# Second self-attention of the second layer in a five-term form, with new instruction orders

### What is the reference?

```python
norm_X = _layernorm(input_features, norm1_w, norm1_b)      # context, 77 rows
norm_F_L = _layernorm(query_feature, norm2_w, norm2_b)     # output of the first layer, 256 rows
attended = _attention(norm_F_L, norm_X, norm_X, scale)
h = gelu(attended @ fc1_w.T + fc1_b)                       # 4 features
cross_attended = h @ fc2_w.T + fc2_b                       # back to 256 features
norm_cross = _layernorm(cross_attended, norm3_w, norm3_b)
self_attended = _attention(norm_cross, norm_cross, norm_cross, scale)
skip_connect = cross_attended + gamma1 * self_attended
return norm_F_L + gamma2 * skip_connect
```

### What does the change do?

Every row of `cross` is now kept as its five weights, `feat` = (4 GELU outputs, 1). The variance of a row is a quadratic form of `feat` with a 5x5 matrix, and so are the scores (`forms`, 11 rows of 5, made once at the start from the centred, folded rows of w5 = fc2_w and fc2_b: steps km, fold, kt, kg). Per element: GpSimd applies the forms (hv: nine dependent instructions; xs: seven in four stages) and writes both sides of the score product, stacked as high and low parts along the contraction (20 of 65 columns, and a row for the shift). The transposes (xT), scores (s2), maxima (DVE), their transpose into the shift row (mT2), and the score product the other way round with the shift inside (e2) follow; one exponential writes the probabilities already in the layout that the next product needs. That product (u2) gives 5 weighted sums and the denominator. `feat` and the normalised sums are stacked in high and low parts (fs), turned (fT), and one fp32r product with `mix` per 128 rows (f2) gives the whole skip connection, which VectorE adds to `nF*n2w`. In the first half the softmax is no longer normalised before its product: the h4 product is turned round, with a column of ones, and divided afterwards. Layer-norm statistics of `cross`, nCT, p2T, pv2 and two additions and one product of 256 features on GpSimd are gone. All orders are new.

```diff
     "pool": """
-        hi.0@-1 pm.0@7 lnstat.nf@-2 hi.1@-1 bC@-3 ms.sa@2 hi.2@-1 hi.3@-1 hi.4@-1 lnstat.nc@-2 hi.5@-1 fold@1 lnstat.nx@-1 bF@-2 hi.6@-1 hi.7@-1 ms.mlp@0
-        pm.1@2 ms.ca@1
+        ms.mlp@-5 ms.ca@-4 bF@-7 lnstat.nf@-6 fold@1 pm.2@7 pm.0@18 hi.0@-5 ms.sa@-2 fs@-7 hi.1@-5 lnstat.nx@-5 hi.2@-5 hi.3@-5 hv@-6 pm.1@-2 hi.4@-5 hi.5@-5
+        xs@-6 hi.6@-5 hi.7@-5
     "pe": """
...
+        pv.sa.3@0 E.ca.0@-1 E.ca.1@-1 dnp.2@-2 dnp.3@-2 gu.6@-2 gu.7@-2 E.ca.2@-1 E.ca.3@-1 pv.ca.0@-1 xT@-3 S.sa.0@1 S.sa.1@1 pv.ca.1@-1 dnp.4@-2 s2@-3
+        wo.sa@0 v.sa@1 dnp.5@-2 S.sa.2@1 S.sa.3@1 dnp.6@-2 dnp.7@-2 wo.ca@-1 nXT@-2 S.sa.4@1 S.sa.5@1 mT2@-3 S.sa.6@1 v.ca@0 T.mlp@-1 e2@-3 S.sa.7@1 T.ca@0
+        gu.0@-1 maxT.sa@1 gu.1@-1 qk.ca@0 E.sa.0@1 u2@-3 gu.2@-1 E.sa.1@1 E.sa.2@1 gu.3@-1 nFT@-2 E.sa.3@1 E.sa.4@1 pv.sa.0@1 fT@-3 sc@-2 f2@-3 E.sa.5@1
+        pv.sa.1@1 E.sa.6@1 S.ca.0@0 pv.sa.2@1 S.ca.1@0 E.sa.7@1 pT@-2 dnp.0@-1 S.ca.2@0 S.ca.3@0 h4@-2 dnp.1@-1 T.sa@2 maxT.ca@0 gu.4@-1 qk.sa@2 gu.5@-1 kg@9
+        cT.ca@1 kt@17
...
+            def fold(n):
+                if at_first(n):
+                    pool.wait_ge(s_mask, 6)
+                    pool.wait_ge(s_bc, 4 * 16)
+                    tt = nc.gpsimd.tensor_tensor
+                    tt(w_mean[:], w_mean[:], is_u[:], ALU.mult).then_inc(s_fold, 1)
+                    tt(g1_r, g1_r, g2_r, ALU.mult).then_inc(s_fold, 1)
+                    pool.wait_ge(s_fold, 2)
+                    tt(wm, w5_sb[:], wide(w_mean), ALU.subtract).then_inc(s_fold, 1)
...
+            def spread(n):
...
+                tt(prod[:], feat[:, :, 0:RANK].unsqueeze(2).to_broadcast(four), forms[:, 0:FEAT].unsqueeze(1).to_broadcast(four), ALU.mult).then_inc(done.sem, 1)
+                pool.wait_ge(done.sem, done.at(n, 1))
+                tt(pair[:], prod[:, :, :, 0:2], prod[:, :, :, 2:4], ALU.add).then_inc(done.sem, 1)
...
+                tt(crs[:], cvar[:], half_neg[:], ALU.pow).then_inc(done.sem, 1)
...
+            def h4(n):
...
+                nc.vector.reciprocal(rZ[:], ps[:, :, FC]).then_inc(S["hz"].sem, 1)
...
+                nc.vector.tensor_tensor(hpre[:], ps[:, :, 0:FC], rZ[:].unsqueeze(2).to_broadcast([P, QT, FC]), ALU.mult).then_inc(S["hz"].sem, 1)
...
             def h4(n):
...
                 ps = mfill(n, "h4")
-                mm(ps[0:HALF + FC, 0:T], xf[:], lpT, start=True, stop=True).then_inc(S["h4"].sem, 1)
+                for q in range(QT):
+                    last = mm(ps[:, q * RANK:(q + 1) * RANK], lpT[:, q * P:(q + 1) * P], xf[:], start=True, stop=True)
+                last.then_inc(S["h4"].sem, 1)
+            def t_sides(n):
+                pe.wait_ge(S["xs"].sem, S["xs"].at(n, 7))
+                ps = mfill(n, "xT")
+                for side in range(2):
+                    for q in range(QT):
+                        last = nc.tensor.transpose(ps[0:TURN, side * T + q * P:side * T + (q + 1) * P], sides[:, q, side, :], ident[:])
+            def s2(n):
+                pe.wait_ge(S["xTe"].sem, S["xTe"].at(n, 1))
+                ps = mfill(n, "s2")
+                for q in range(QT):
+                    last = mm(ps[:, q * T:(q + 1) * T], sidesT[:, 1, q * P:(q + 1) * P], sidesT[:, 0, :], start=True, stop=True)
+            def mT2(n):
...
+                    last = nc.tensor.transpose(ps[0:TURN, q * P:(q + 1) * P], smax[:, q:q + TURN], ident[:])
+            def e2(n):
...
+                    last = mm(ps[:, kt * T:(kt + 1) * T], sidesT[:, 0, kt * P:(kt + 1) * P], sidesT[:, 1, :], start=True, stop=True)
+            def u2(n):
...
+                        last = mm(ps[:, q * (RANK + 1):(q + 1) * (RANK + 1)], sp2[:, kt, q * P:(q + 1) * P], keys[:, kt, :], start=(kt == 0), stop=(kt == QT - 1))
+            def t_stack(n):
...
+                    last = nc.tensor.transpose(ps[0:TURN, q * P:(q + 1) * P], stack[:, q, :], ident[:])
             def f2(n):
...
-                    mm(ps[:, q * D:(q + 1) * D], g_r[:, q * P:(q + 1) * P], fc2_hi[:], start=True, stop=False)
-                    last = mm(ps[:, q * D:(q + 1) * D], g_r[:, q * P:(q + 1) * P], fc2_lo[:], start=False, stop=True)
+                    last = mm(ps[:, q * D:(q + 1) * D], stackT[:, q * P:(q + 1) * P], mix[:], start=True, stop=True)
...
-            def t_nC(n):
-                pe.wait_ge(S["nc", "cen"].sem, S["nc", "cen"].at(n, QT))
-                transposes(n, "nCT", "nCTmm", nC, QT, P, C)
-
-            def s2(n):
...
-                    for c in range(C):
-                        last = mm(ps[:, q * T:(q + 1) * T], nCT[:, c, q * P:(q + 1) * P], nCT[:, c, :], start=(c == 0), stop=(c == C - 1))
-            def t_p2(n):
-                pe.wait_ge(S["sp2"].sem, S["sp2"].at(n, QT))
-                transposes(n, "p2T", "p2Tmm", sp2, QT, P, QT)
-            def pv2(n):
...
-                    for kt in range(QT):
-                        last = mm(ps[:, q * D:(q + 1) * D], p2T[:, kt, q * P:(q + 1) * P], nC[:, kt, :], start=(kt == 0), stop=(kt == QT - 1))
```

More of the change, by code:

```diff
@@ L90 @@
 MAX_AHEAD = max(a for e in STEPS for _, a in STEPS[e])
-FIRST, LAST = 2 - MIN_AHEAD, B - 1 - MAX_AHEAD
-MRING_STEPS = ("gu", "nFT", "nXT", "sc", "pT", "h4", "f2", "nCT", "s2", "p2T", "pv2")
+ONCE = ("wl", "ls", "lb", "ws", "fc", "pm", "fold", "km", "kt", "kg")
+FIRST, LAST = 2 - MIN_AHEAD, B - 1 - max(a for e in STEPS for step, a in STEPS[e] if step[0] not in ONCE)
+MRING_STEPS = ("gu", "nFT", "nXT", "sc", "pT", "h4", "xT", "s2", "mT2", "e2", "u2", "fT", "f2")
 def users(engine, wanted):
@@ L155, in build @@
         NORM_AT = {"sa": 0, "ca": 1, "mlp": 2}
-        bc = sb("bc", [P, KEPT, D])
+        n2w_b = sb("n2w_b", [P, D])
         FOLDED = {"sa_wq": "sa", "sa_wk": "sa", "sa_wv": "sa", "ca_wq": "ca", "gate": "mlp", "up": "mlp"}
         fc1t_sb = sb("fc1t_sb", [P, C, FC])
[L159 to L162, removed]
+        fc1b_sb = sb("fc1b_sb", [SKV, FC])
+        forms = sb("forms", [P, FEAT + 1, RANK])
+        mix = sb("mix", [P, D], F32R)
         ident = sb("ident", [P, P])
         half_neg = sb("half_neg", [P, QT])
+        ones = sb("ones", [P, QT])
         x_sb = sb("x_sb", [P, QT, D])
@@ L232, in build @@
         lp = sb("lp", [P, QT, SKV])
[L233 to L242, removed]
+        lpT = sb("lpT", [SKV, T])
+        xf = sb("xf", [SKV, RANK])
+        rZ = sb("rZ", [P, QT])
+        hpre = sb("hpre", [P, QT, FC])
+        feat = sb("feat", [P, QT, FEAT])
+        prod = sb("prod", [P, QT, FEAT, RANK])
+        pair = sb("pair", [P, QT, FEAT, 2])
+        vg = sb("vg", [P, QT, FEAT])
+        hv = sb("hv", [P, QT, RANK])
+        cvar = sb("cvar", [P, QT])
+        crs = sb("crs", [P, QT])
+        keys = sb("keys", [P, QT, RANK + 1])
+        qraw = sb("qraw", [P, QT, RANK])
+        qry = sb("qry", [P, QT, RANK])
+        sides = sb("sides", [P, QT, 2, TURN])
+        sidesT = sb("sidesT", [P, 2, T], F32R)
+        smax = sb("smax", [P, QT + TURN - 1])
+        sp2 = sb("sp2", [P, QT, T])
+        rU = sb("rU", [P, QT])
+        stack = sb("stack", [P, QT, TURN])
+        stackT = sb("stackT", [P, T], F32R)
+        w5_sb = sb("w5_sb", [STACK, D])
+        n2b_r, n3w_r = nF[0:STACK, 0], nF[0:STACK, 1]
+        g2_r, n3b_r = nFT[0:STACK, 0], nFT[0:STACK, 1]
+        g1_r = sp2[0:STACK, 0]
+        wm, mix_f = o_sb[0:STACK, 0], o_sb[0:STACK, 1]
+        is_h, is_u, is_hi, is_lo, is_one = (sb(f"is_{k}", [STACK, 1]) for k in ("h", "u", "hi", "lo", "one"))
+        w_mean, w_sum = (sb(f"w_{k}", [STACK, 1]) for k in ("mean", "sum"))
+        wcT = sb("wcT", [P, C, RANK])
+        w6T = sb("w6T", [P, C, RANK + 1])
         ring = [st.enter_context(nc.psum_tensor(f"ring{i}", [P, 2, 512], F32)) for i in range(2)]
@@ L261, in build @@
         s_normw = sem("norm_weights_loaded")
[L262 to L263 removed]
+        s_tail = sem("tail_constants_set")
+        s_wsum = sem("row_sums")
+        s_lo = sem("mix_low_masked")
+        s_mask = sem("masks_made")
+        s_fold = sem("mix_folded")
+        s_mix = sem("mix_split")
+        s_gram = sem("gram_products")
+        s_wc = sem("centred_rows")
+        s_form = sem("forms_made")
         x_in = sig("x_in", 16)
@@ new lines, in fold @@
+                    pool.wait_ge(s_fold, 2)
+                    tt(wm, w5_sb[:], wide(w_mean), ALU.subtract).then_inc(s_fold, 1)
+                    tt(n3w_r, n3w_r, g1_r, ALU.mult).then_inc(s_fold, 1)
+                    tt(n3b_r, n3b_r, g1_r, ALU.mult).then_inc(s_fold, 1)
+                    tt(g2_r, g2_r, wide(is_h), ALU.mult).then_inc(s_fold, 1)
+                    pool.wait_ge(s_fold, 6)
+                    tt(n3w_r, n3w_r, wide(is_u), ALU.mult).then_inc(s_fold, 1)
+                    tt(n2b_r, n2b_r, n3b_r, ALU.add).then_inc(s_fold, 1)
@@ new lines, in sided @@
+            def sided(n):
+                done = S["xs"]
+                pool.wait_ge(S["hv"].sem, S["hv"].at(n, 9))
+                if not_first(n):
+                    pool.wait_ge(S["u2"].sem, S["u2"].at(n - 1, 1))
```

(115 more changed lines are left out.)

298 lines of the change are left out of this document (166 added, 132 removed).

### What does the profiler show before the change?

How to read it: one execution, slowest core, us unless ns; L and a number is a source line. 1 busy time by engine, 2 the same in 40 slices (tenths; PEclk the granted TensorE clock), 3 DMA queues, 4 the chain that set the end, 5 groups by cost and what they waited for, 6 DMA issues and landing times.

```text
span 1064.5 us, 21748 instructions
## 1 busy us (share of the span) xinstructions
PE 936.5 (88%) x8160; PEld 767.7 (72%) x8160; DVE 750.5 (70%) x1607; ACT 587.6 (55%) x1252; POOL 249.4 (23%) x306
## 2 busy tenths in 40 slices
PE   1467799999999999999999999999999999887754
PEld 1345577878788787878787878778787878676642
DVE  4624667778687877777777868787777777766642
ACT  4333354665747465656566574756575656645432
POOL 3110011222223132223232222313222322232322
PEclk9676899999999999999999999999999999999975
DMA  5421212121212112121212121121212121010000
GB/s 171 147 72 53 83 43 72 56 71 56 81 31 65 60 50 71 53 79 55 80 57 81 57 70 33 63 69 52 70 57 81 57 71 57 12 42 11 14 10 10
DMA packets 69154, 64.47 MB, mean 61 GB/s; under 512 B 17185, under 2 KB 64202, under 8 KB 69066
## 3 DMA queue, kind: packets, MB, share of 16 engines
q1 hardware_dynamic: 69066, 63.28, 18.5%
HBM read 16.96 MB, written 4.19 MB: 20 GB/s over the span
## 4 chain that ended last, share of the span: by engine, by line
PE 78%; DVE 9%; ACT 6%; issue 5%; DMA 1%; POOL 1%; SPq 0%; ACTq 0%; DVEq 0%; POOLq 0%
PE ring L953 18%; PE mring L953 17%; PE od L1048 9%; PE ring L1014 7%; PE ring L1034 6%; PE down_ps L1079 6%; DVE mx_sa L797 3%; PE mring L1146 3%; PE mring L1158 3%; ACT probs L650 2%; PE mring L1089 2%; PE ring L961 2%; ACT L650 1%; DVE l_buf L881 1%; PE mring L1109 1%
## 5 line engine op out<-in xcount | busy, mean ns | idle before, releaser
L650 ACT ACTIVATE probs<-ring 128x1024 f32<-128x1024 f32 (+1 forms) x192 | 189.1, 1021 | 36.8 <-PE ring L1034 34.7
L515 POOL TENSOR_TENSOR hidT_lo<-hid,hidT_hi 128x256 fp32r<-128x256 f32 x128 | 93.8, 733 | 347.5 <-ACT hidT_hi L673 347.3
L797 DVE TENSOR_REDUCE mx_sa<-ring 128x4 f32<-128x1024 f32 x128 | 153.8, 1216 | 19.4 <-PE ring L1014 19.3
L1014 PE MATMUL ring<-pk_sa 63*128 63x256 f32 x512 | 67.3, 345 | 23.1 <-DMA pk_sa<-qkT 12.1
L802 DVE TENSOR_REDUCE mx_ca<-ring 128x4 f32<-128x308 f32 x128 | 55.0, 474 | 40.3 <-PE ring L1014 40.2
L846 DVE SCALAR_TENSOR_TENSOR hid<-hid,mring 128x256 f32<-128x256 f32 x128 | 53.5, 418 | 38.2 <-ACT hid L665 37.6
L1079 PE MATMUL down_ps<-down_hi,hidT_hi 128*128 128x256 f32 x256 | 78.5, 307 | 0.0
L1014 PEld LDWEIGHTS ring<-pk_sa 63*128 63x128 f32 x512 | 41.3, 199 | 48.2 <-DVE mx_sa L797 13.9
L1079 PE MATMUL down_ps<-down_lo,hidT_hi 128*128 128x256 f32 x256 | 72.2, 282 | 0.0
L1079 PE MATMUL down_ps<-down_hi,hidT_lo 128*128 128x256 f32 x256 | 71.8, 281 | 0.0
L1048 PE MATMUL od<-probs,vz_sa 128*32 128x256 f32 x1024 | 71.1, 397 | 0.2
(11 more groups left out here) (230 smaller groups left out, 2538.6 us busy)
## 6 DMA issues: line engine op xcount, KB each, us to landing
pk_sa<-qkT SPq DMA_DIRECT2D x96, 256.0 KB, 2.7
qpk_ca<-qkT SPq DMA_DIRECT2D x48, 256.0 KB, 2.6
x_sb<-x SPq DMA_DIRECT2D x16, 256.0 KB, 3.3
x_res<-x SPq DMA_DIRECT2D x16, 256.0 KB, 2.9
out<-o_sb SPq DMA_DIRECT2D x16, 256.0 KB, 2.2
kpk_ca<-qkT SPq DMA_DIRECT2D x48, 78.0 KB, 2.1
ctx_sb<-ctx SPq DMA_DIRECT2D x16, 77.0 KB
ctx_l<-ctx SPq DMA_DIRECT2D x16, 77.0 KB
```

What stands on the lines that cost most here:

```text
L515: nc.gpsimd.tensor_tensor(hidT[1][:, m % HID, :], hid[:, m % 2, :], hidT[0][:, m % HID, :].bitcast(F32), ALU.subtract).then_inc(S["hidlo"] ...
L650: nc.scalar.activation(granule(g, tag)[0:rows_, i0:i0 + 2, :, :].rearrange("p i h t -> p h i t"), ring_tile(("E", tag, k))[0:rows_].rearra ...
L797: nc.vector.tensor_reduce(mx[tag][:, :, :, k].rearrange("p q h -> p h q"), ps[:].rearrange("p h (q t) -> p h q t", t=T), AX_X, ALU.max).th ...
L1014: last = mm(ps[:, half, col:col + kw], qpk[tag][r, slot, q * P:(q + 1) * P], kpk[tag][r, slot, :], start=True, stop=True)
```

### What were the times without the change?

| | |
|---|---|
| median of 3 runs | 1065.95 us (1064.72 to 1071.12) |
| profiled execution, span | 1064.5 us |
| PE busy | 936.5 us (88%), 8160 matmuls |
| VectorE (DVE) busy | 750.5 us (70%) |
| ScalarE (ACT) busy | 587.6 us (55%) |
| GpSimd (POOL) busy | 249.4 us (23%) |
| chain that ended last | PE 78%, DVE 9%, ACT 6%, issue 5% |
| one iteration in the middle (s2 of one element to s2 of the next) | 520.28 to 578.07 us |

### Did it help?

New time over old: 0.9587, so faster.

| | before | after |
|---|---|---|
| median | 1067.3 us (4 runs) | 1023.63 us (4 runs) |
| lowest to highest | 1064.72 to 1071.12 | 1021.28 to 1027.03 |
| ratio | | 0.9587, 95% interval 0.9558 to 0.9617 |
| profiled span | 1064.5 us | 1020.2 us |
| PE / DVE / ACT / POOL busy | 936.5 / 750.5 / 587.6 / 249.4 us | 899.7 / 672.6 / 546.0 / 261.6 us |

A forecast was written before the change was run, and what follows sets the result against it. TensorE was taken to bound the steady part: 5.5 us removed and 2.0 added per element, net 3.5, about 56 us over 16. 1066 - 56 + 5 at the start, less 3, gave 1012 us, 8 in 10 between 994 and 1036.

The forecast's parts named there:

- e2: TensorE, second attention: the product for shifted scores, within the four fp32r matmuls for scores and shifted scores, 0.48 us in all.
- Work removed per element: TensorE, per element: fp32 scores, values product, eight transposes, most of h4 and two f2 matmuls go, 5.5 us.
- Work added: TensorE, per element: four fp32r matmuls, eight transposes and six narrow fp32 products come in, 2.0 us.
- the six fp32 products with 5 or 6 output columns: TensorE, per element: estimated at 0.11 us each, 0.66 us in all.
- the eight transposes: TensorE, per element: xT, mT2 and fT at 0.11 us each, 0.88 us in all.
- the four fp32r matmuls: TensorE, per element: scores and shifted scores, 0.48 us in all.
- Waits: Steady part: POOL's some seventeen small dependent instructions should add only latency that the pipeline hides; no time was added.
- The start: Kernel start: twelve fold instructions on POOL, some 0.72 us each, and the 5x5 forms come first, adding 5 us.
- The end: Last element's chain: loses slow fp32 products, gains POOL steps; even or a few us shorter, 3 us in the sum.
- The rival: POOL's in-order list delays the down projection's hi step; with shared mring, TensorE stops 5 us/iteration: 1090 us; slower, chance 0.05.

### Why was the prediction right, and where its terms were off?

**The main cause.** An iteration is bound by TensorE, and TensorE has less to do. Its busy time per element at full clock fell from 56.24 to 52.50 us and its idle time rose from 1.54 to 2.23, so the iteration went from 57.78 to 54.73; the kernel went from 1067.3 to 1023.6 us, ratio 0.9587 (0.9558 to 0.9617). The strongest evidence is the reverse: with eight plain fp32 products per element put back under the new orders, 3.07 us of TensorE time, and nothing else changed, the iteration at full clock grew by 2.2 us and the kernel took 1068.6 us, ratio to before 1.0012 (0.9978 to 1.0047), though VectorE and ScalarE still had less work there. That it came back to just the old time is partly chance: most of its iterations also ran at a lower granted clock (about 0.97) and took about 1.4 us more than at full clock.

**The forecast** was 1012 us (994 to 1036) from a cut of 3.5 us of TensorE time per element, 5 us lost at the start and 3 won at the end. 1023.6 lies in the range, and the mechanism held. Several sizes did not, and that they came out near the forecast is partly luck: the form saved less than forecast, new orders that the forecast had given nothing made up for it, and too small a loss at the start stood against too small a gain at the end.

- *Work removed per element, forecast 5.5 us.* From start to start in the timeline: s2 1.92, pv2 1.65, the transposes nCT and p2T 1.03, h4 0.59, and for f2, which shrank from 0.67 to 0.42, the difference of 0.25: together 5.4 us. Held.
- *Work added, forecast 2.0 us.* Counted the same way it is 3.5 us: u2 0.92, xT 0.59, e2 0.54, h4 0.47, mT2 0.43, fT 0.27, s2 0.23. This is the term that was mis-sized. Half of the miss is the six fp32 products with 5 or 6 output columns, put at 0.11 us each, the time of a transpose; they take 0.23 each. An fp32 product appears as two matmuls, each with its own load of 128 stationary columns, and 8 of them in u2 take 0.92 to 0.99 us, 0.12 each, with 6 moving columns; with 256 moving columns a matmul of an fp32 product cost 0.24 us (s2 before, 1.92 us for 8), only twice as much. The Trainium skill, page TensorE: Matmul & The Clock Gate, section Back-to-back issue gap, says of a stream of such pairs that the spacing is set by the load and the matmul together. The trace fits this, with records of these loads up to 192 ns long; no run changed the load alone. The rest of the miss is small groups: the eight transposes took 1.3 us instead of 0.88 and the four fp32r matmuls 0.77 instead of 0.48. The first pair of matmuls of a new group takes longer than the next ones (0.32 us against 0.24 behind u2), and the form has eight groups where the forecast summed single instructions.
- *The form alone therefore saves 2.0 us, not 3.5.* That TensorE's busy time still fell by 3.74 is due to instructions that the change left alone: they take 1.7 us less per iteration, for instance 22.7 instead of 23.6 us for the fp32r products of projections and gates. The new orders put groups of a kind together (two gate/up fills in 2.84 us, where one of these took 1.41 to 1.64 before). The forecast had given the orders nothing. That the orders do this is read from the two traces, not from a run with new orders and the old form, which can't be built. Two runs that only moved steps within the orders changed TensorE's busy time by +0.3 and -0.2 us, so orders alone do move it; a change of 1.7 us is not shown by any run. Taking 1.7 us of fp32 products out of the old kernel under its old orders gives a size for the form's share: the iteration fell by 1.38 us, the kernel by 1.4% (ratio 0.9861, 0.9840 to 0.9881). Scaled to 2.0 us, an estimate, that is 1.6 of the 3.05 us of an iteration. The other 1.4 came with the new orders and the lighter VectorE and ScalarE together; how they share it is open.
- *Waits, for which the forecast put nothing.* TensorE's idle time rose from 1.54 to 2.23 us an iteration, nearly all of it in one stretch of 7 us. GpSimd multiplies nF by n2w (1.27 us) right behind the rstd of cross-attention's norm, and VectorE's xn_a, next on the chain to the transposes, needs 1.38 us for its pair instead of 0.61. With GpSimd's product moved to a place some 10 us earlier, and nothing left out, TensorE's idle time was 1.66 us, the iteration took 53.93 us and the kernel 1013.4 (ratio 0.9476, 0.9446 to 0.9507), about 1% or 10 us less. Two other readings of the same idle time fell: putting a TensorE product of 1.4 us into the stretch left the kernel at 1024.9 us, and taking 1.6 us of VectorE's maxima out of it shortened the iteration by 0.25 us only.
- *The start, forecast 5 us lost.* The first rstd is 6.1 us later, but at the first MLP the loss is 9.9 us. Without the one-time work on masks, fold and forms the kernel took 1012.5 us (ratio 0.9485, 0.9451 to 0.9518), 11 us less; of the 9.9 us at the first MLP 3.4 went with it, and 6.7 at the fourth element. So this work costs the kernel more than the 5 us forecast. The cause of the remaining 6.4 us is open. VectorE's load counts there: with four of the eight row maxima of self-attention taken over half the keys only, the first MLP's norm came 5.4 us earlier, and the kernel took 1014.6 us (ratio 0.9530, 0.9474 to 0.9586).
- *The end, forecast 3 us won.* It is 13.9 us. With one element left, TensorE waits often and runs part of the time at half clock. From the start of the last h4 product to the end it takes 21.4 us instead of 27.4. The two fp32 products took 3.76 and 3.79 us there before:

```profile
1048.87 3.76 PE mring L1146 x8
...
1056.47 3.79 PE mring L1158 x8
```

  and the new products are short:

```profile
1005.26 1.13 PE mring L1316 x4
...
1007.06 0.81 PE mring L1323 x2
...
1011.76 1.89 PE mring L1345 x8
```

  The other 7.9 us lie between the norm of the last MLP and that h4 product, where the element before still has its second attention; no run took them apart.

- *The rival,* that TensorE waits for GpSimd's high/low split behind its new chains of small instructions, did not come about. The chain of nine takes 3.2 us, and TensorE's wait for the split, at its weight loads, is small over 180 us (us in total, times, longest):

```profile
PEld down_ps L1240 <- POOL hidT_lo L559: 1.2, 3, 0.4
```

### What carries over to other kernels?

Price a small product from a small product in a trace, with the first matmul of its group, and not by its output columns: here a product of five or six columns in fp32 cost 0.23 us, as much as two transposes of 128 at 0.11. When work is taken from the bound engine, look at what it had covered: here a fifth of the cut under the old orders was lost to waits, and the serial chain of a norm across three engines came out as the next limit. A wide GpSimd instruction that nobody waits for still belongs away from VectorE's instructions on such a chain.

### What did the runs show of the hardware?

- A GpSimd product of 128x512 with both inputs in SBUF held up a VectorE tensor_scalar of 128x256 from SBUF to SBUF. The first xn_a started at 532.2 us, took 1117 ns instead of 342, and ended at 533.3 us, just after GpSimd's product, 531.93 to 533.20 us; the second took 342 ns again:

```profile
L932 DVE TENSOR_SCALAR xn_a<-h_ca,ca_rstd x2: 342/730/1117, 532.2 to 533.3; 128x256 f32<-128x256 f32 x2
```

  The Trainium skill, page SBUF — State Buffer, section Who interferes with whom, has a tensor_scalar in a 2-port mode and a GpSimd instruction share one port pair as a lock: the one that comes second waits for the whole instruction of the other instead of running slower. The times agree with that; that xn_a runs in such a mode is not shown by itself. The run with the product moved, where all twenty xn_a of this norm between 300 and 850 us took 341 to 348 ns, agrees as well.
- The granted clock had short dips in the changed kernel's steady part that the kernel before did not show from 300 to 850 us (mean 0.99 against 1.00). One iteration of ten at a mean of 0.94 took 56.48 us instead of 54.73, part of it at 1.2 instead of 2.4 GHz, which is about 0.2 us an iteration. With the eight fp32 products put back the dips were more frequent: seven of ten iterations ran at a mean of about 0.97. TensorE was busy 96% of the time from 300 to 850 us in the changed kernel, 97.6% with the products put back and 97.5% in the kernel before, which had none; what brings the dips was not tried.
